# A graph network kernel: x loaded in setup, tables stored five blocks at a time, degree counts in the first edge pass, compare constants in PSUM

## What was changed

x transposed, W1 and b1 are loaded during setup into tiles that live until the first pass is over. The tables are made in ten batches of five blocks, each with one VectorE instruction per table and one store per table. The degree counts move from the third pass to the first, one group behind. The ranks' compares read the row of node numbers and the triangular mask from a copy in PSUM (`fixed`); the two new compares of the degree counts read theirs from SBUF.

```diff
@@ -135,6 +136,11 @@
                 sp.dma_start(m.bases[:, :], d.ends[0:1, :]).then_inc(w_in, 16)
                 sp.dma_start(m.cols[:, :], d.cols).then_inc(w_in, 16)
                 sp.dma_start(m.w2t[:, :], d.w2t).then_inc(w_in, 16)
+                sp.dma_start(m.w1[:, :], d.w1).then_inc(m.w1_in, 16)
+                sp.dma_start(m.b1[:, :], d.b1.partition_broadcast(P)).then_inc(m.w1_in, 16)
+                for k, arrived in enumerate(m.xt_in):
+                    part = slice(k * XT_BLOCKS * P, (k + 1) * XT_BLOCKS * P)
+                    sp.dma_start(m.xt[:, part], d.xT[:, part]).then_inc(arrived, 16)
                 sp.wait_ge(w_in, 48)
                 sp.wait_ge(blank_ok, 1)
...
     with ctx:
-        w = sb("w", [P, 2 * D])
-        b1 = sb("b1", [P, D])
-        xt = [sb(f"xt{k}", [P, P]) for k in range(R)]
-        tab = [sb(f"tab{k}", [P, D + TB_W]) for k in range(R)]
-        ps = [pb(f"ps{k}", [P, 2 * D]) for k in range(R)]
-        w_in, mm, tab_ok = (sem(x) for x in ("w_in", "mm", "tab_ok"))
-        xt_in = [sem(f"xt_in{k}") for k in range(R)]
-        tab_out = [sem(f"tab_out{k}") for k in range(R)]
+        tab = [sb(f"tab{p}", [P, G, D + TB_W]) for p in range(2)]
+        ps = [pb(f"ps{p}", [P, G + 1, 2 * D]) for p in range(2)]
+        mm, tab_ok = sem("mm"), sem("tab_ok")
+        tab_out = [sem(f"tab_out{p}") for p in range(2)]
+        S = 3 if placed else 2
         with nc.Block() as block:
-            @block.sync
-            def _(sp):
-                sp.dma_start(w[:, :], d.w1).then_inc(w_in, 16)
-                sp.dma_start(b1[:, :], d.b1.partition_broadcast(P)).then_inc(w_in, 16)
-
-                def body(i):
-                    for k in range(R):
-                        if not first(i):
-                            sp.wait_ge(mm, i * R - R + k + 1)
-                        sp.dma_start(xt[k][:, :], d.xT[:, ds(i * (R * P) + k * P, P)]).then_inc(xt_in[k], 16)
-                turns(sp, NB // R, body)
-
             @block.tensor
             def _(pe):
-                pe.wait_ge(w_in, 32)
-
-                def body(i):
-                    for k in range(R):
-                        pe.wait_ge(xt_in[k], i * 16 + 16)
-                        if not first(i):
-                            pe.wait_ge(tab_ok, i * (S * R) - S * R + S * k + S)
-                        nc.tensor.matmul(ps[k][:, :], xt[k][:, :], w[:, :], start=True, stop=True).then_inc(mm, 1)
-                turns(pe, NB // R, body)
+                pe.wait_ge(m.w1_in, 32)
+                for n in range(BATCHES):
+                    if n * G % XT_BLOCKS == 0:
+                        pe.wait_ge(m.xt_in[n * G // XT_BLOCKS], 16)
+                    if n >= 2:
+                        pe.wait_ge(tab_ok, (n - 1) * S)
+                    for b in range(G):
+                        last = nc.tensor.matmul(ps[n % 2][:, b, :], m.xt[:, (n * G + b) * P:(n * G + b + 1) * P],
+                                                m.w1[:, :], start=True, stop=True)
+                    last.then_inc(mm, 1)
 
             @block.vector
             def _(v):
-                v.wait_ge(w_in, 32)
-
-                def body(i):
-                    for k in range(R):
-                        v.wait_ge(mm, i * R + k + 1)
-                        if not first(i):
-                            v.wait_ge(tab_out[k], i * 32)
-                        nc.vector.tensor_tensor(tab[k][:, 0:D], ps[k][:, 0:D], b1[:, :], ALU.add).then_inc(tab_ok, 1)
-                        nc.vector.tensor_scalar(tab[k][:, D:2 * D], ps[k][:, D:2 * D], 0.0, None,
-                                                ALU.add).then_inc(tab_ok, 1)
-                        if placed:
-                            nc.vector.tensor_scalar(tab[k][:, 2 * D:2 * D + 1], m.place[:, ds(i * R + k, 1), 1], 0.0,
-                                                    None, ALU.add).then_inc(tab_ok, 1)
-                turns(v, NB // R, body)
-
-            @block.gpsimd
-            def _(g):
-                g.nop()
+                v.wait_ge(m.w1_in, 32)
+                for n in range(BATCHES):
+                    p = n % 2
+                    v.wait_ge(mm, n + 1)
+                    if n >= 2:
+                        v.wait_ge(tab_out[p], n // 2 * 32)
+                    nc.vector.tensor_tensor(tab[p][:, :, 0:D], ps[p][:, 0:G, 0:D],
+                                            m.b1[:, :].unsqueeze(1).to_broadcast([P, G, D]), ALU.add
+                                            ).then_inc(tab_ok, 1)
+                    nc.vector.tensor_scalar(tab[p][:, :, D:2 * D], ps[p][:, 0:G, D:2 * D], 0.0, None,
+                                            ALU.add).then_inc(tab_ok, 1)
+                    if placed:
+                        nc.vector.tensor_scalar(tab[p][:, :, 2 * D], m.place[:, n * G:(n + 1) * G, 1], 0.0,
+                                                None, ALU.add).then_inc(tab_ok, 1)
 
             @block.scalar
             def _(act):
-                def body(i):
-                    for k in range(R):
-                        act.wait_ge(tab_ok, i * (S * R) + S * k + S)
-                        row = ds(i * (R * P) + k * P, P)
-                        act.dma_start(d.ta[row, :], tab[k][:, 0:D]).then_inc(tab_out[k], 16)
-                        act.dma_start(d.tb[row, 0:W], tab[k][:, D:D + W]).then_inc(tab_out[k], 16)
-                turns(act, NB // R, body)
-                for k in range(R):
-                    act.wait_ge(tab_out[k], 32 * (NB // R))
+                for n in range(BATCHES):
+                    rows = slice(n * G * P, (n + 1) * G * P)
+                    act.wait_ge(tab_ok, n * S + 1)
+                    act.dma_start(d.ta[rows, :].rearrange("(b p) f -> p b f", p=P), tab[n % 2][:, :, 0:D]
+                                  ).then_inc(tab_out[n % 2], 16)
+                    act.wait_ge(tab_ok, n * S + S)
+                    act.dma_start(d.tb[rows, 0:W].rearrange("(b p) f -> p b f", p=P), tab[n % 2][:, :, D:D + W]
+                                  ).then_inc(tab_out[n % 2], 16)
+                for p in range(2):
+                    act.wait_ge(tab_out[p], 32 * (BATCHES // 2))
 
 
 class Ranks:
...
@@ -344,7 +335,9 @@
                      d.rowf[which, :, ds(i * (2 * GE) + p * GE, GE)].partition_broadcast(P)).then_inc(row_in[p], 16)
 
     def start(v):
-        step(v, nc.vector.memset(table[0][:, 0, :], 0.0), zeroed, 1)
+        nc.vector.tensor_copy(fixed[:, 0, :], m.before[:, :]).then_inc(zeroed, 1)
+        nc.vector.tensor_copy(fixed[:, 1, :], m.iota_row[:, :]).then_inc(zeroed, 1)
+        step(v, nc.vector.memset(table[0][:, 0, :], 0.0), zeroed, 3)
 
     def finish(v, n, p, col):
 
@@ -362,13 +355,12 @@
         v.wait_ge(row_in[p], i * 16 + 16)
         lo = m.lo[:, which, ds(at, CG)].unsqueeze(2).to_broadcast([P, CG, P])
         hi = m.hi[:, which, ds(at, CG)].unsqueeze(2).to_broadcast([P, CG, NB])
-        nc.vector.tensor_tensor(ohl[p][:, :, :], m.iota_row[:, :].unsqueeze(1).to_broadcast([P, CG, P]),
-                                lo, ALU.is_equal)
-        nc.vector.tensor_tensor(ohh[p][:, :, :], m.iota_row[:, 0:NB].unsqueeze(1).to_broadcast([P, CG, NB]),
-                                hi, ALU.is_equal).then_inc(onehot, 1)
+        nc.vector.tensor_tensor(ohl[p][:, :, :], fixed[:, 1:2, :].to_broadcast([P, CG, P]), lo, ALU.is_equal)
+        nc.vector.tensor_tensor(ohh[p][:, :, :], fixed[:, 1:2, 0:NB].to_broadcast([P, CG, NB]), hi, ALU.is_equal
+                                ).then_inc(onehot, 1)
         for c in range(CG):
             nc.vector.scalar_tensor_tensor(same[c][:, :], keyrow[p][:, 0, c * P:(c + 1) * P],
-                                           m.key[:, which, ds(at + c, 1)], m.before[:, :], ALU.is_equal, ALU.mult,
+                                           m.key[:, which, ds(at + c, 1)], fixed[:, 0, :], ALU.is_equal, ALU.mult,
                                            accum_out=inside[p][:, c:c + 1]).then_inc(compared, 1)
         if not (first(i) and p == 0):
...
@@ -698,12 +693,27 @@
                     nc.vector.bn_stats(stats[:, ds(n - 1, 1), :].rearrange("p a s -> p (a s)"),
                                        h1[p][:, :]).then_inc(measured, 1)
 
+                def spread(p, n, fresh):
+
+                    v.wait_ge(picked, n)
+                    if not fresh:
+                        v.wait_ge(degrees_ok, n - 2)
+                    nc.vector.tensor_scalar(low[p][:, :], m.iota_row[:, :], m.win_lo[:, ds(n - 1, 1)], None,
+                                            ALU.is_equal)
+                    nc.vector.tensor_scalar(high[p][:, :], m.iota_row[:, 0:NB], m.win_hi[:, ds(n - 1, 1)],
+                                            m.hits[:, ds(n - 1, 1)], ALU.is_equal, ALU.mult).then_inc(spread_ok, 1)
+
                 def body(i, k, pair, p, n, fresh):
                     r.compare(v, pair, p)
                     if not (first(i) and k == 0):
```

(75 more changed lines are left out.)

## What the kernel has to compute

```python
src, dst = (edge_index[0], edge_index[1])
h = concatenate([x[src], x[dst]], axis=1) @ W1.T + b1
h = relu(_batchnorm(h, g1, be1))          # statistics over all edges
h = h @ W2.T + b2
edge_updates = relu(_batchnorm(h, g2, be2))
x_out = segment_sum(edge_updates, dst, num_segments=6250)
x = _layernorm(x + x_out)
...  # the second layer: attention over the edges; it needs, per node, how many edges leave and enter it
```

## Where the time went without the edit

| what | us |
|---|---|
| median of the runs | 4454.56 |
| profiled execution, and its span | 4458.1, 4456.4 |
| setup | 0 to 27 |
| tables: starts of two store issues for one table in a row (L304) | 86.12, 87.20 |
| tables | 27 to 91 |
| first edge pass | 91 to about 1108 |
| busy in 500 to 1000: GpSimd, TensorE, VectorE | 381.7, 404.6, 376.3 |
| third pass: start of the degree matmul's weight loads in three groups | 1396.02, 1398.03, 1400.04 |
| third pass: start of the weight loads that follow it | 1396.24, 1398.25, 1400.26 |
| third pass: starts of `low`, `high` and the compare after them | 1396.93, 1397.13, 1397.34 |
| TensorE busy in 1500 to 1700 | 200.0 |

### Its profile

The page is one execution under the profiler, slowest core; times in us unless marked ns, Lnnn a source line. Parts: engine busy times, 40 slices in busy tenths (PEclk is TensorE's granted clock), DMA queues, the critical chain, the costliest instruction groups (busy, mean ns, idle before and its releaser), DMA issues. The chain is left out here.

```text
span 4456.4 us, 78163 instructions
## 1 busy us (share of the span) xinstructions
PE 3436.9 (77%) x15511; PEld 2330.1 (52%) x15511; DVE 3212.5 (72%) x7817; ACT 2212.9 (50%) x6682; POOL 2540.8 (57%) x2708
## 2 busy tenths in 40 slices
PE   4877878777889997587777778777777777739995
PEld 2655656555349996355445445454444454414443
DVE  4777777777676776457767667667677676689996
ACT  0666666666644443326556555555565565520002
POOL 2777777776001111677777777777777777731110
PEclk7778777787889998788888888888888888869997
DMA  6777777776754443578888888888887878848772
GB/s 161 190 191 193 192 189 193 191 189 177 297 186 122 131 130 112 161 223 245 240 249 239 250 246 238 246 250 236 250 243 239 251 236 249 250 174 319 301 304 81
DMA packets 538298, 953.73 MB, mean 214 GB/s; under 512 B 132321, under 2 KB 336354, under 8 KB 525154
## 3 DMA queue, kind: packets, MB, share of 16 engines
q0 software_dynamic: 115040, 475.92, 34.0%
q1 hardware_dynamic: 344738, 362.52, 30.0%
q10 hardware_dynamic: 78464, 114.72, 7.1%
HBM read 772.44 MB, written 180.39 MB: 214 GB/s over the span
## 5 line engine op out<-in xcount | busy, mean ns | idle before, releaser
L1708 PE MATMUL edgeso_ps<-edgeso_win,edgeso_pick 128*128 128x384 f32 (+2 forms) x2352 | 730.5, 475 | 501.4 <-DVE edgeso_msg L1830 500.8
L687 POOL DMA_INDIRECT firsto_gs<-ta,firsto_idx x784 | 771.0, 983 | 308.8 <-issue 219.9
L1642 POOL DMA_INDIRECT msg_s<-edgeso_msg,edgeso_to x784 | 776.3, 990 | 244.6 <-issue 227.3
L1635 POOL DMA_INDIRECT edgeso_rows<-tn,edgeso_idx x784 | 754.4, 962 | 247.6 <-issue 234.5
L1708 PEld LDWEIGHTS edgeso_ps<-edgeso_win,edgeso_pick 128*128 128x128 f32 x2352 | 484.9, 244 | 688.7 <-issue 616.1
L1902 ACT ACTIVATE edgeso_ftr<-edgeso_ps 128x128 f32<-128x128 f32 (+1 forms) x1176 | 295.4, 295 | 927.6 <-PE edgeso_ps L1708 895.9
L1885 ACT ACTIVATE edgeso_run<-edgeso_run,edgeso_weight 128x64 f32<-128x64 f32 x2944 | 722.8, 334 | 1.5
L1828 DVE TENSOR_TENSOR edgeso_fs<-edgeso_ps,edgeso_rows 128x1024 f32<-128x1024 f32 x196 | 239.2, 1221 | 561.3 <-DMA edgeso_rows<-tn,edgeso_idx 437.3
L1725 PE MATMUL edgeso_ps<-edgeso_we,edgeso_fe 128*128 128x256 f32 (+1 forms) x1960 | 554.6, 381 | 0.0
L727 PEld LDWEIGHTS firsto_ps<-ident,firsto_gs 128*128 128x128 f32 x1568 | 260.9, 246 | 365.1 <-DMA firsto_gs<-ta,firsto_idx 328.7
L727 PE MATMUL firsto_ps<-ident,firsto_gs 128*128 128x128 f32 x1568 | 287.3, 341 | 182.5 <-DMA firsto_gs<-ta,firsto_idx 182.2
(11 more groups left out here) (263 smaller groups left out, 5935.6 us busy)
## 6 DMA issues: line engine op xcount, KB each, us to landing
shared<-edgeso_msg ACTq DMA_DIRECT2D x196, 260.0 KB, 4.4
firsto_keyrow<-rowf SPq DMA_DIRECT2D x196, 256.0 KB
shared<-firsto_h ACTq DMA_DIRECT2D x196, 256.0 KB
second_h<-shared SPq DMA_DIRECT2D x98, 512.0 KB, 4.8
thirdo_h<-shared SPq DMA_DIRECT2D x196, 256.0 KB, 2.6
edgeso_fe<-in_fe SPq DMA_DIRECT2D x196, 256.0 KB, 4.6
edgeso_win<-tn SPq DMA_DIRECT2D x196, 192.0 KB, 7.7
firsto_target<-rowf SPq DMA_DIRECT2D x196, 128.0 KB
```

Of the source, the lines that this page charges most:

```text
L687: g.indirect_dma_start(gs[k][:, c, :], None, d.ta, bass.IndirectOffsetOnAxis(ap=idx[k][:, c:c + 1], axis=0)).then_inc(got[k], 16)
L1635: g.indirect_dma_start(rows[p][:, c, :], None, d.tn, bass.IndirectOffsetOnAxis(ap=idx[p][:, c:c + 1], axis=0)).then_inc(got[p], 16)
L1642: g.indirect_dma_start(d.msg_of[0], bass.IndirectOffsetOnAxis(ap=to[p][:, c:c + 1], axis=0), msg[0][p][:, c, :], None).then_inc(put[p], 16)
L1708: last = nc.tensor.matmul(ps[p % 2][:, c, a * D:b * D], pick[p][:, c * P:(c + 1) * P], win[p][:, a * D:b * D], start=False, stop=True, ski ...
```

## A guess before measuring

Limits were ScalarE's store queue in the tables, GpSimd's gathers in the first pass and TensorE in the third; savings of 21, 20 and 43 us sum to 84, 4454.6 to about 4371, predicted 4375 us with a few for new waits, range 4345 to 4405.

## Timing with the edit

Change in run time: -2.2%.

The changed kernel takes 4358.16 us (median of 4 runs, 4354.94 to 4359.94), the kernel before on the same chip 4457.02 us. The ratio is 0.9778, with a 95% interval of 0.9761 to 0.9795: 98.9 us, 2.2%, are saved.

A forecast was written before the change was run, and what follows sets the result against it.

The forecast's parts named there:

- All three terms: Forecast savings in the first layer: 21 us in the tables, 20 in the first pass, 43 in the third.
- Third pass, 43 us forecast: TensorE limits at 2.01 us per group; dropping the degree matmul saves 0.22 us times 196, 43 us.
- Tables, 21 us forecast: Tables' stage, 64.3 us paced by ScalarE's store issues, falls to 40 us, less 3 us more setup: 21 us saved.
- The 37.2 us of TensorE in the sum: TensorE's busy time in the tables' stage, named with 27 us of stores as what is left there.
- The 3 us that setup was to grow by: Setup before the tables was to take 3 us more for x.
- First pass, 20 us forecast: GpSimd's gathers limit; constants in PSUM bring back 0.04 us times 784, 31 us, of which 20 us counted as saved.
- The discount of 11 us: First pass: 31 us from shorter gathers counted as 20, with VectorE at 4.9 us against GpSimd's 5.0 and possibly disturbed gathers.
- The strongest rival: VectorE or TensorE becomes the first pass's limit: 125 us lost against 64 won, 4515 us; chance of slower 0.03.

## Review

### Why the prediction came out right, and which terms were off

The kernel was forecast at 4375 us with a range of 4345 to 4405, and took 4358.16 us. All three terms had the right sign and named the right limit of the stage before, and all three were too small: 84 us were counted, 98.9 were saved.

- **The main cause** has three parts, and each was taken back alone in the changed kernel. With the degree counts back in the third pass that pass grew by 47.5 us and the kernel took 4405.43 us; with the old tables that stage grew by 25.4 us, to 4385.48 us; and with the compare constants back in SBUF the first pass grew by 62.7 us, to 4428.25 us. Of the 62.7 us, 26.5 are the gain against the kernel before, and the rest is what pays for the moved counts.
- **Third pass, 43 us forecast.** TensorE had no idle time at 2.01 us per group, and without the degree matmul it takes 1.79 us: 44 us, as worked out. The term left out the start of the pass, where 3 us more are gained; 46.9 us in all.
- **Tables, 21 us forecast.** The forecast took ScalarE's queue, with two store issues per 1.08 us, for the limit. The trace bears this out: seven issues followed at that pace when VectorE had done its last instruction. The stage fell from 64 to 38 us. (The 37.2 us of TensorE in the sum are those of 27 to 80 us; the whole stage has 38.6, which changes nothing in it.) The 3 us that setup was to grow by did not come: the first matmul starts at 27.8 us with x already on its way (303 GB/s in setup against 174). The forecast did not name the wait that came in: VectorE waits 11.9 us for stores to free one of two buffers. That the fewer stores alone, without x in setup, would do as much is not shown.
- **First pass, 20 us forecast, 26.5 measured.** The forecast read that GpSimd sets the pace, and that a gather which starts under a VectorE compare of two SBUF operands is held, that is, takes longer than its 0.94 us. The runs show both. In the kernel before, constants in PSUM alone took the gather from 983 to 945 ns and the first pass from 1037.5 to 1008.0 us. The discount of 11 us, for busier engines and for gathers that the new compares might hold, was too large: with the constants in PSUM the counts cost the pass 1 to 3 us (1011.0 against 1009.9 and 1008.0) and the mean gather stayed at 945 ns, though VectorE's busy share rose from 75% to 85% and TensorE had a matmul more.
- **What the sum did not see** is that two of its parts depend on each other. The whole change has both, so the sum was not hurt by it; without the constants it would have been. The move of the counts was priced as 43 us won in the third pass and a little slack used in the first. Done alone, with the compare constants left in SBUF, it made the third pass 47.2 us shorter and the first 39.5 us longer, and the kernel only 9.9 us faster (ratio 0.9974). The strongest rival, 125 us lost in the first pass because VectorE or TensorE becomes its limit, did not come in either case: with the counts moved alone VectorE still waited 45 us in 500 for TensorE, and it was the gathers that grew, to 1032 ns. The slack left in the changed kernel is thin, though: there that wait is 16.7 us in 500, where it was 66.4.
- **Why the two parts belong together.** A gather that starts beside the ranks' compares is held: 1.13 us in the mean at 0.05 to 0.55 us behind the first compare's start in the kernel before, 0.94 in the changed kernel with its constants in PSUM. With the two new compares ahead of them reading from SBUF, and the ranks' constants in SBUF as well, the gathers that start together with the first compare take 1.64 us (0.94 in the kernel before). When those two alone were given a source in PSUM, that fell to 1.01 us, the mean gather from 1027 to 968 ns and the kernel from 4428.25 to 4377.41 us. So the long holds come only where both kinds of instruction read SBUF. In the changed kernel the new compares do read SBUF, and the mean gather is 945 ns all the same: for the gathers, what has to be avoided is the compare with two SBUF operands.

The Trainium skill, in "SBUF — State Buffer", section "Who interferes with whom", says that a VectorE instruction with two SBUF inputs contends with a GpSimd instruction that reads SBUF, and that one with at most one SBUF input, outside the two-port modes, does not. The runs agree: the mean gather took 983 ns with both inputs in SBUF, 945 ns with one of them in PSUM. The same section of the Trainium skill infers that a `tensor_tensor` leaves the making of descriptors alone, since that needs the write side; here gathers beside such compares took up to 1.47 us in the kernel before and up to 1.87 us with the counts in the pass and the constants in SBUF, and the measurement decides. A gather has its row numbers in SBUF; that their reading is what waits is argued from this, not shown.

### What to carry to other kernels

Where GpSimd's indirect DMAs set the pace, look at the spread of their durations and not only the mean: a floor of 0.94 us with a tail up to 1.47 us was here the sign that another engine held them, and the timeline names the instruction beside each long one. A constant operand copied once to PSUM took the hold away, and cost the compares with two operands nothing that these rows show. And before work is moved into the slack of a stage, ask what it does to the engine that sets the pace there, since the price can lie in an interference that busy shares don't show.

### What was unexpected

- PSUM costs the compares with two operands nothing: the 128x512 one takes 683 ns with both operands in SBUF and 682 ns with one in PSUM, the 128x128 ones 349 and 340 ns. The compare `low`, which has one, is slower from PSUM: 334 against 270 ns.
- The interference also goes the other way. In the changed kernel, where the gathers are not held, 30 of the 196 `low` and 35 of the 196 `high` took over 0.33 us (up to 0.50), and all but one of these ran while a gather was under way that had started 0.45 to 0.68 us earlier. With PSUM as their source none took over 0.34 us. The line of `low` in the changed kernel (ns min/median/max):

```profile
L701 DVE TENSOR_SCALAR firsto_low<-iota_row,win_lo x196: 269/271/499, 80.7 to 1055.8; 128x128 f32<-128x128 f32 x196
```
- Two short VectorE instructions that hold gathers hardly at all by themselves (945 ns with them in the pass) make the hold by those behind them ten times as long for a gather that starts together with the first of those (0.69 us over the floor of 0.94, against 0.07 with the two reading PSUM). Why a gather loses its turn just there is open.
- TensorE's granted clock in 500 to 1000 us was 0.77 before, 0.82 with the counts moved alone, 0.83 with the constants in PSUM alone and 0.87 in the changed kernel. So it did not fall with the added matmul. Each is a single execution, though, and the changed kernel with its constants in SBUF, whose first pass does the same work as the one with 0.82, shows 0.79. Why it moves is open. The stage gains little by it, as the gathers set its pace.
